# State space layers as one sequence of chunks, one chunk prepared ahead of the experts

### What is the reference?

```python
h = _L0_tok_ref(x, L0_tok_W, L0_tok_b)            # (64, 64, 64): mean over hidden of x @ W.T + b
h = jnp.concatenate([h, txt], axis=1)             # (64, 96, 64)
h = h + _L0_attn_ref(_layernorm(h, axis=-1), ...) # 4 state space layers
h = h + _L0_ffn_ref(_layernorm(h, axis=-1), ...)  # 16 experts, top 2
h = h + _L1_attn_ref(_layernorm(h, axis=-1), ...) # attention, 8 heads
h = h + _L1_ffn_ref(_layernorm(h, axis=-1), ...)  # recurrence with gates, over 96 positions

def _ssm_layer(h, A, B, C, D):                    # each of the 4 layers
    Cbar = C.mean(0)
    BT = B.T
    DT = D.T
    def step(state, u):
        y = jnp.einsum('bnh,n->bh', state, Cbar) + u @ DT
        new_state = jnp.einsum('nm,bmh->bnh', A, state) + (u @ BT)[:, :, None]
        return (new_state, y)
    ...
    y = jax.nn.gelu(y, approximate=False) + h
    return _ln(y)

gate_logits = x @ gate_w + gate_b                 # the experts
topk_vals, topk_idx = jax.lax.top_k(gate_logits, K)
topk_w = jax.nn.softmax(topk_vals, axis=-1)
h = jax.nn.relu(jnp.einsum('bsh,ehf->bsef', x, w1) + b1)
expert_out = jnp.einsum('bsef,efh->bseh', h, w2) + b2
```

### What does the change do?

Chunks now hold consecutive positions, so the Toeplitz product of a chunk reaches only later columns (`t0` to T), and the carry of a chunk is copied by ScalarE as soon as that chunk is summed. The 24 chunks of the four layers and the six of the output product form one sequence in every engine's program. The product with D and the spread of the carry are split by position within a pair. In the first stage, tokens, powers and normalisation are interleaved chunk by chunk, and the load of the layers' weights is issued between the second and third chunk of x. Ahead of the experts stand all of chunk 0 and the turn and logits of chunk 1; the rest of the preparation is put into expert slots by four tables, of which TensorE's is shown. The output bias comes in by a matmul with a row of ones. The filling matmuls of the last 64 steps are wider, one stands ahead of a step's other matmuls in every fourth step, and the row of ones for the recurrence's bias is written by a DMA in place of a VectorE memset; the residual of the last chunk begins four slots earlier, and the stores' loop is unrolled.

```diff
-    WBW = T // 2 + T - 1
+    WB0 = 4 * KC
+    WBW = WB0 + T - 2
+    NS3 = L * (NK // KC)
...
+        PREP_PE = {5: ("t1", "i0"), 7: ("x2",), 9: ("x3", "i1"), 10: ("g2",), 11: ("g3",), 13: ("x4",), 19: ("t2",), 20: ("t3",), 22: ("i2",),
+                   26: ("x5",), 27: ("g4",), 28: ("g5",), 31: ("i3",), 39: ("t4", "t5"), 41: ("i4", "i5")}
...
+        GPART = ((0, CH), (CH, 2 * CH), (2 * CH, 4 * CH), (4 * CH, NM))
+        GOPS, GEXP = 19, 9
...
-        XB = (3 * E + 2, 3 * E + 13, None, None, NPR + 14, NPR + 34)
...
+        XB = (3 * E + 2, 3 * E + 13, None, None, NPR + 14, NPR + 30)
...
+                if c == 2:
+                    layer_weights()
...
+            WRITES = {0: (0,), 13: (1,), 28: (2,), 29: (3,), 48: (4, 5)}
...
+            assert nsq == 6 and len(XFOLD) == 4 and NJ == NC == 6
+            power(0)
+            power(1)
+            act.wait_ge(S("p_wm"), 1)
+            tokens(0)
+            power(2)
+            tokens(1)
+            power(3)
+            tokens(2)
+            squares_0(0)
+            power(4)
+            tokens(3)
+            power(5)
+            squares_0(1)
...
+            for n in range(NS3):
+                if n + 1 < NS3:
+                    ssm_gelu(n + 1)
+                ssm_uf(n + 3)
+                if n + 2 < NS3:
+                    ssm_c(n + 2)
+                ssm_sq(n)
+                if n == 0:
+                    ssm_x(5)
...
+            krylov(0)
+            for f in range(1, NF):
+                tokens(0, f)
+            krylov(1)
+            for f in range(1, NF):
+                tokens(1, f)
+            krylov(2)
+            front(0)
...
+            for n in range(NS3):
+                ssm_y(n)
+                if n:
+                    ssm_var(n - 1)
+                ssm_centre(n)
+                if n < 3:
+                    ssm_in(n + 3)
...
+            ssm_out(0)
+            en_front(0)
+            ssm_out(1)
+            ssm_out(2)
+            en_back(0)
+            ssm_out(3)
+            en_front(1)
+            inputs_low(0)
+            en_back(1)
+            ssm_out(4)
+            gates(0)
+            ssm_out(5)
+            inputs_low(1)
+            weights()
...
+            def prep_dve(g):
+                for part, c, *k in prep(PREP_DVE, g):
+                    if part == "G":
+                        gate(c, k[0])
+                    elif part == "f":
+                        en_front(c)
+                    elif part == "b":
+                        en_back(c)
+                    else:
...
-            def toeplitz(l, j):
-                pe.wait_ge(S("s_uf"), l * NJ + j + 1)
-                for tt in range(2 * KC * j, 2 * KC * (j + 1)):
-                    o = T // 2 - 1 - tt
-                    r = slice(64 * (tt % 2), 64 * (tt % 2) + 64)
-                    mm = pe.matmul(PS[r, 6, 0:T], UF[:, tt // 2, r],
-                                   WB[:, l, o:o + T], start=(tt < 2), stop=(tt >= T // 2 - 2))
-                if j == NJ - 1:
-                    mm.then_inc(S("s_cps"), 1)
...
-            def layer(l, last=False):
-                pe.wait_ge(S("s_cc"), l + 1)
-                for j in range(3):
-                    spread(j)
-                for j in range(3, NJ):
-                    du(l, j)
-                    spread(j)
-                for j in range(NJ):
-                    pe.wait_ge(S("s_un"), l * NJ + j + 1)
-                    pe.wait_ge(S("s_uf"), l * NJ + NJ + j - 1)
-                    feature_major(j)
-                    if not last and j:
-                        toeplitz(l + 1, j - 1)
-                        if j >= NJ - 3:
-                            pe.wait_ge(S("s_gelu"), l * NJ + j + 1)
-                            du(l + 1, j - (NJ - 3))
-                if not last:
-                    toeplitz(l + 1, NJ - 1)
-            for l in range(L):
...
+            def toeplitz(n):
+                l, j = n // NJ, n % NJ
+                pe.wait_ge(S("s_uf"), n + 1)
+                if n:
+                    pe.wait_ge(S("s_cc"), n)
+                else:
+                    pe.wait_ge(S("p_wb"), 2)
+                t0 = j * 4 * KC
+                for k in range(KC):
+                    for a in range(2):
+                        o = WB0 - 1 - 4 * k - a
+                        r = slice(64 * a, 64 * a + 64)
+                        mm = pe.matmul(PS[r, 6, t0:T], UF[:, j * KC + k, r], WB[:, l, o:o + T - t0],
+                                       start=(j == 0 and k == 0), stop=(j == NJ - 1 and k == KC - 1), skip_group_check=True)
+                mm.then_inc(S("s_cps"), 1)
+            def du(n):
+                l, j = n // NJ, n % NJ
+                if n >= 2:
+                    pe.wait_ge(S("s_gelu"), n - 1)
+                for k in range(KC):
+                    for h in range(2):
+                        r = slice(64 * h, 64 * h + 64)
+                        pe.matmul(PS[:, n % 2 * 2 + h, k * D:(k + 1) * D], UF[r, j * KC + k, :], bdt[r, l + 1, r], start=(k == 0), stop=False)
+            def spread(n):
+                j = n % NJ
+                pe.wait_ge(S("s_cc"), n + 1)
+                c = Cx[:, :].rearrange("p (k h s) -> p s h k", h=2, s=2)
+                for h in range(2):
+                    for a in range(2):
+                        mm = pe.matmul(PS[64 * a:64 * a + 64, n % 2 * 2 + h, 0:KC * D].rearrange("p (k d) -> p k d", d=D), ii[:, :].bitcast(F32),
+                                       c[:, a, h, j * KC:(j + 1) * KC].unsqueeze(2).to_broadcast([128, KC, D]), start=False, stop=True)
                 mm.then_inc(S("s_du"), 1)
-            def feature_major(j):
+            def out_product(j):
+                n = NS3 + j
...
+            pe.wait_ge(S("ii"), 2)
+            pe.wait_ge(S("one"), 1)
+            normalised(0)
+            powers(6)
             win(0)
-            win(1)
-            normalised(NJ - 2)
-            normalised(NJ - 1)
-            win(2)
-            for j in range(NJ):
-                pe.wait_ge(S("w_u"), j + 1)
-                if j < 2:
-                    pe.wait_ge(S("w_x"), NJ - 1 + j)
-                else:
-                    pe.wait_ge(S("s_uf"), j - 1)
-                feature_major(j)
-                if j == 0:
-                    pe.wait_ge(S("p_wb"), 2)
-                else:
-                    toeplitz(0, j - 1)
-                if j + 3 < NJ:
-                    win(j + 3)
-            pe.wait_ge(S("w_u"), NJ)
...
+            inputs_turn(0)
+            logits(0)
+            out_product(NJ - 1)
+            inputs_turn(1)
+            gates_turn(0)
+            logits(1)
...
+            def fill(g, n):
+                if g >= LS1 and step_at(g) < T - 1:
+                    b = 0 if step_at(g) <= LAST_C[-1] + 1 else 1
+                    pe.matmul(PS[:, b, 0:n], W1f[:, 0, :], w2s[:, 0:8, :].rearrange("p e d -> p (e d)")[:, 0:n], start=True, stop=True)
+            def columns(g):
+                t = step_at(g)
+                return (288, 512, 224, 288)[t % 4] + (160 if residual(g, "n0", "n1", "n2", "mu") else 0) + (224 if residual(g - 1, "turn") else 0)
...
+                for part, c in prep(PREP_PE, g):
+                    if part == "x":
+                        inputs_turn(c)
+                    elif part == "g":
+                        logits(c)
+                    elif part == "t":
+                        gates_turn(c)
+                    else:
+                        bias_out(c)
...
+                if g >= LS1 and t % 4 != 2 and t not in LAST_O and not residual(g, "ao0", "ao1", "turn"):
+                    fill(g, columns(g))
...
-                    n = (256, 448, 176, 272)[t % 4] + (160 if residual(g, "n0", "n1", "n2", "mu") else 0)
```

More of the change, by code:

```diff
@@ L67, in early_fusion @@
         LS = sb("LS", [128, 448])
+        one = sb("one", [D + 1, 128])
         P2 = sb("P2", [128, 1024])
@@ new lines, in en_squares, with x_bank_in, l_bank @@
+        def en_squares(c):
+            if c >= 4:
+                return bdf[1][:, 0:512]
+            o = c * 512 if c < 2 else 2048 + (c - 2) * 512
+            return Y2[:, o:o + 512]
+        def x_bank_in(c):
+            return 4 if c in (0, 2, 5) else 5
+        def l_bank(p):
+            return (3, 4, 4, 5)[p]
+        GPART = ((0, CH), (CH, 2 * CH), (2 * CH, 4 * CH), (4 * CH, NM))
+        GOPS, GEXP = 19, 9
+        GSEQ = (0, 1, 2, 3, 4, 5, 6, 7, 12, 8, 9, 10, 11, 13, 14, 15, 16, 17, 18)
@@ L595, in settle, with add_beta @@
+            def add_beta(c, g):
+                pool.wait_ge(S("m_x"), g)
+                pool.wait_ge(S("en_c"), c + 1)
+                pool.wait_ge(S("ld_moe"), 16 * 12)
+                hc = H[:, c * CH:(c + 1) * CH, :]
+                pool.tensor_tensor(hc, hc, bet[:, :].unsqueeze(1).to_broadcast([128, CH, D]), ALU.add).then_inc(S("hb"), 1)
+            prepared(0)
+            prepared(1)
             def settle(j, part):
@@ new lines, in _ @@
+            ssm_uf(0)
+            ssm_x(2)
```

(200 more changed lines are left out.)

539 lines of the change are left out of this document (252 added, 287 removed), and 6 rows, old and new, of the table PREP_DVE.

### What does the profiler show before the change?

The page is one execution under the profiler, slowest core; times in us unless marked ns, Lnnn a source line. Parts: engine busy times, 40 slices in busy tenths (PEclk is TensorE's granted clock), DMA queues, the critical chain, the costliest instruction groups (busy, mean ns, idle before and its releaser), DMA issues.

```text
span 830.1 us, 16710 instructions
## 1 busy us (share of the span) xinstructions
PE 706.8 (85%) x6544; PEld 412.2 (50%) x6544; DVE 515.6 (62%) x1098; ACT 368.5 (44%) x694; POOL 229.2 (28%) x203
## 2 busy tenths in 40 slices
PE   3677878854579999988898799989899998989897
PEld 3675645633442222245233344347567776556564
DVE  3865685568956556366558766558777774565532
ACT  2232444432424455645444555536565654333322
POOL 4256754475500032111023111113432421000000
PEclk9989689876569999999999999989999999999855
DMA  9840000000035343200332223100000000000000
GB/s 189 146 78 9 1 1 1 2 0 1 0 102 172 108 130 120 74 2 3 100 92 78 74 79 100 40 1 2 2 2 1 2 2 5 11 12 10 9 7 10
DMA packets 42403, 36.87 MB, mean 44 GB/s; under 512 B 20888, under 2 KB 29848, under 8 KB 42328
## 3 DMA queue, kind: packets, MB, share of 16 engines
q1 hardware_dynamic: 41242, 35.57, 16.3%
q10 hardware_dynamic: 1088, 0.26, 0.2%
HBM read 33.85 MB, written 1.97 MB: 43 GB/s over the span
## 4 chain that ended last, share of the span: by engine, by line
PE 56%; DVE 24%; ACT 7%; issue 6%; POOL 3%; DMA 2%; SPq 1%; DVEq 0%; POOLq 0%; ACTq 0%
PE PS L1662 10%; PE PS L1649 9%; PE PS L1625 5%; PE PS L1911 4%; PE PS L1697 3%; PE PS L1676 3%; DVE XC L991 2%; PE PS L1611 2%; PE PS L1753 2%; PE PS L1405 2%; PE PS L1718 2%; PE PS L1764 2%; PE PS L1414 2%; DMA BIG<-in_x 2%; DVE am L1171 2%
## 5 line engine op out<-in xcount | busy, mean ns | idle before, releaser
L1662 PE MATMUL PS<-Y,W1f 64*128 64x512 f32 x384 | 109.1, 647 | 5.1 <-DVE Y L1132 2.8
L1649 PE MATMUL PS<-XC,w2s 128*64 128x512 f32 x384 | 103.3, 617 | 0.4 <-ACT BIG L736 0.4
L745 ACT ACTIVATE XC<-PS 128x1024 f32<-128x1024 f32 x68 | 69.4, 1022 | 52.0 <-PE PS L1649 42.9
L1132 DVE TENSOR_TENSOR Y<-XD,UF 128x512 f32<-128x512 f32 x96 | 67.6, 715 | 14.8 <-DMA UF<-gd 9.2
L1625 PEld LDWEIGHTS PS<-LS,V 64*64 64x64 f32 x1140 | 45.9, 149 | 59.2 <-DVE LS L1274 54.1
L604 POOL TENSOR_TENSOR st<-st,mhalf 128x8 f32<-128x8 f32 x12 | 21.6, 1796 | 186.0 <-DVE st L1119 186.0
L1625 PE MATMUL PS<-LS,V 64*64 64x32 f32 x1140 | 56.8, 236 | 11.9 <-DVE LS L1274 10.5
L1261 DVE SCALAR_TENSOR_TENSOR LS<-LS 128x32 f32<-128x32 f32 x96 | 19.5, 204 | 64.4 <-ACT LS L860 41.2
L1649 PEld LDWEIGHTS PS<-XC,w2s 128*64 128x64 f32 x384 | 19.1, 134 | 72.7 <-issue 63.4
L1662 PEld LDWEIGHTS PS<-Y,W1f 64*128 64x128 f32 x384 | 30.1, 187 | 50.3 <-DVE Y L1132 24.8
L1911 PE MATMUL PS<-w2s,W1f 128*128 128x176 f32 (+6 forms) x106 | 50.8, 569 | 0.0
(11 more groups left out here) (245 smaller groups left out, 1477.4 us busy)
## 6 DMA issues: line engine op xcount, KB each, us to landing
UF<-gd SPq DMA_DIRECT2D x192, 128.0 KB, 2.9
BIG<-in_x SPq DMA_DIRECT2D x8, 512.0 KB, 12.3
out<-X SPq DMA_DIRECT2D x48, 32.0 KB, 2.0
W1f<-in_L_ffn_w SPq DMA_DIRECT2D x2, 512.0 KB, 6.1
EX<-in_L_ffn_w SPq DMA_DIRECT2D x1, 1024.0 KB, 15.1
H<-in_txt SPq DMA_DIRECT2D x2, 256.0 KB, 12.1
w2s<-in_L_ffn_w SPq DMA_DIRECT2D x1, 512.0 KB, 9.3
gd<-EX SPq DMA_DIRECT2D x6, 64.0 KB, 1.7
```

The costliest lines, as they stand in the source:

```text
L745: act.activation(Hb[:, b:b + 2, :], PS[:, b:b + 2, :], ACT.Relu).then_inc(S("m_h"), 1)
L1132: dve.tensor_tensor(Rb[:, n % 4, :], XD[:, q * 512:(q + 1) * 512], GB[:, n % NS, :], ALU.mult).then_inc(S("m_x"), 1)
L1649: mm = pe.matmul(PS[64 * h:64 * h + 64, 6, :], w2s[:, 2 * p + h, :], Hb[:, n % 2 * 2 + h, :], start=(p == 0), stop=(p == E // 2 - 1))
L1662: mm = pe.matmul(PS[:, n % 2 * 2 + h, :], W1f[r, 2 * p + h, :], Rb[r, n % 4, :], start=True, stop=True)
```

### How long did it take before?

| what | value |
|---|---|
| median of three runs | 837.49 us |
| the profiled execution's own time | 831.87 us |
| its span | 830.1 us |
| TensorE matmul busy | 706.8 us (85%) |
| VectorE busy | 515.6 us (62%) |
| ScalarE busy | 368.5 us (44%) |
| GpSimd busy | 229.2 us (28%) |
| mean granted TensorE clock | 0.903 |

### What was expected?

Before the experts, waits rather than one engine bound the kernel; from 280 us on TensorE is fully busy. Savings of 37, 5 and 30 us, less 8 and 3 added back, give -61 from about 833: 772 us, between 745 and 802.

### What happened to the run time?

Change in run time: -8.7%.

The changed kernel takes 753.81 us (median of ten runs, 747.98 to 759.49) against 829.78 us for the kernel before (ten runs beside it, 821.22 to 838.92). The ratio is 0.9132, with an interval of 0.9084 to 0.918. The profiled execution took 757.76 us, its span is 756.0 us and its mean granted clock 0.961.

What follows compares the result with a forecast made beforehand.

Steps and rivals of the forecast that it cites:

- the main mechanism: State space layers: triangular Toeplitz matmuls and the missing barrier let layers overlap, saving 37 us.
- the sum: Whole kernel: -37 - 5 - 30 + 8 + 3 = -61 us, from about 833 to 772 us.
- the tail: End of the recurrence: wider filling matmuls change the time by zero, give or take 6 us.
- The prediction's 37: Start of layers to output product: 126.9 us, holding 101 of TensorE work, falls to 90 at full clock with narrower rows.
- The start of the layers: First stage: loads and powers ordered by arrival let the first layer start some 5 us sooner.
- The preparation ahead of the experts: Output product to experts: 62.5 us falls to 32 with chunk 0 alone ahead, saving 30.
- the stretch from the last logits to the first expert: End of the preparation, 230.87 to 247.97 us: 17 us that remain.
- the work ahead of it: Preparation before that last stretch: one chunk's normalising, turning and gate chain, about 15 us.
- What goes back among the experts: Expert slots: five chunks' turns and logits add 8 us; late gates and in-order waits may add 3.
- The halving for the higher clock: Expert slots: moved turns and logits cost 15 us at the low clock, perhaps 8 at full.

### Why was the prediction right, and which steps missed?

The prediction was 772 us, 745 to 802, and faster; the kernel takes 753.81. The direction and the main mechanism were right. Of the 18.2 us between forecast and median, the sum started 3.2 too high (about 833, where the kernel before has 829.78), and one step of the sum, the tail, was wrong by 17.8; the misses of the other steps nearly cancel, which is luck.

The main cause of the gain is that the state space layers overlap: it gives 40.2 of the 74.1 us between the two traces. The stretch from the first Toeplitz product to the first output product went from 126.7 to 86.5 us, 40.2 less; the prediction said 37. TensorE's wait for the normalised chunks of the layer before fell from 21.6 to 2.7 us, and as it no longer stands still its granted clock in the stretch rose from 0.85 to 1.00. With a border put back between layers (no chunk of a layer turned before all six of the layer before are normalised), and the narrower Toeplitz products and the carry per chunk kept, the stretch took 132.3 us and the kernel 795.1. So without overlap the narrower products and the carry per chunk do not bring the stretch below that of before, and most of what a border costs is waiting, 34.9 of 45.8 us. (That border is stricter than the one of before, where a layer could turn and multiply its first chunks while the last ones of the layer before were being normalised.) The prediction's 37 was 26 us of idle time and 11 of work; measured were 23 and 17 (TensorE's work 100.0 us before, 83.3 after). In the kernel with borders, where the products are as narrow and the clock is 0.81, that work is 95.1 us, so most of the 17 comes with the clock and not with the narrower products.

The failed step is the tail, the last 64 steps of the recurrence: "I put at zero, give or take 6" was 17.8 us. The trace of before held the answer: from about 782 us to the end its clock was 0.50, that is 1.2 for 2.4 GHz, and four steps took 10.42 us in place of 6.84. With the new filling, which is wider and also stands around the turns of chunks, the clock stays at 1.00 and four steps take 6.81 us. With the new filling alone in the kernel before the tail took 116.2 us in place of 132.1, and with the old filling alone put back in the changed kernel 131.1 in place of 114.3, and that kernel between 763.3 and 776.0 us, above all executions of the changed one. Which part of the new filling does it, width or place, was not tried. The prediction looked at the fillers as work on the path and not at the clock that they hold. By the Trainium skill, page TensorE: Matmul & The Clock Gate, section What's actually happening, "the default state is throttled, and activity releases the throttle". The traces agree in part: with more columns of work that nobody reads the clock stays at 1.00 and the tail is 16 us shorter. But from 790 to 820 us of the kernel before TensorE is recorded as busy in 10.00 of every 10 us and the clock stays at 0.50.

The start of the layers was put at 5 us sooner and came 13.6 sooner (44.9 for 58.5 us). The prediction did not work this term out from rows. Putting the weights' load back behind x and the text cost 3.2 us of it; the rest, with chunk 0 no longer behind the normalising of the others, is argued and not shown.

The preparation ahead of the experts was to fall by 30 us to 32; it fell by 24.0 to 33.1. The start of the experts before was misread: 247.97 us is a later piece of the chain, and the first expert matmul was at 242.3. What remains fits by luck: the stretch from the last logits to the first expert was put at 17 us and was 11.4 before and 5.8 after (158.7 to 164.5), while the work ahead of it was put at 15 and took 27.3.

What goes back among the experts was put at 11 us and measured 17.0. Turns and logits were put at 8 for five chunks; they are those of four, since the second chunk's stay ahead of the experts, and took 10.6. The halving for the higher clock failed at the logits: those of six chunks took 11.4 us before, those of four take 8.0 now. For the logits of one chunk TensorE needed 1.89 us at a clock of 0.50 before, where they take the lower and the upper half of the partitions in turn, each half with a bank of its own; in the changed kernel, where all take partitions 0 to 63 and one bank, it needs 3.56 us at 0.50 and 1.96 at 1.00. Whether the halves or the banks do it was not tried. A further 1.8 us are bias products, which the sum left out, and 4.8 are the experts' own matmuls: 1.1 at a low clock at their start, most of the rest in two places behind logits where the clock fell to 0.50. In the trace of the kernel with the old filling, the same program up to the tail, the clock did not fall there and the stretch took 123.9 us in place of 127.7, so 3.8 of the 17.0 us are not the change's own.

So the preparation's move nets 7 us in these traces, 24.0 less 17.0, and is the smallest of the gains. Against a kernel with most of the same operations ahead of the experts scattering is worth more: that one took 778.5 us, its experts starting 44.2 us later and their stretch 18.6 us shorter.

Between attention and tail the changed kernel took 349.5 us for 345.0. The kernel with the old filling, the same program there, took 341.3, at a granted clock of 0.98 for 0.96, so this moves by some us from run to run and is not the change's.

Sum of the misses by stage: -3.2 (layers), -8.6 (start), +6.0 (preparation), +6.0 (experts), +4.5 (between) and -17.8 (tail), together -13.1 us, from -61 to -74.1. Without the tail they come to +4.7.

### What carries over to other kernels?

A border between layers costs the time in which the last chunk passes through the other engines, and work at a lower clock behind it: here 11.6 and some 4 us each. If the carry is there per chunk, make the layers one sequence. Before pricing a change of filler or pacing matmuls, read the granted clock of the stretch, and price the stretch at both levels by the period of its steps (here 6.84 and 10.42 us). Work moved from an idle front into a stretch that TensorE fills costs there more than its own matmuls: 10.6 us of turns and logits came with 13.2 to 17.0 us of a longer stretch. And when operations move, see whether they still use the same partitions and banks in turn.

### What did the runs show of the hardware that was not expected?

Adding work to TensorE made the recurrence's tail 16 us shorter, at full clock until its last matmul. From 790 to 820 us of the kernel before TensorE is recorded as busy throughout, and its clock stood at 0.50. In the changed kernel the clock fell from 1.00 to 0.50 at 198 us, right behind the logits of two chunks (matmuls with 16 moving columns), with TensorE busy 6.00 of the 6 us before. In another execution of the same program up to there it did not fall. The logits of a chunk took 1.89 us at 0.50 in two partition halves and two banks in turn, and 3.56 in one half and one bank. Executions of one kernel differ in their clock: the kernel before took 822.4 us at a mean of 0.918 and 842.7 at 0.890.
